# Fourteen extra 512-column products on TensorE, in three places of a four-layer decoder kernel

**Trace summary.** The page is one execution under the profiler, slowest core; times in us unless marked ns, Lnnn a source line. Parts: engine busy times, 40 slices in busy tenths (PEclk is TensorE's granted clock), DMA queues, the critical chain, the costliest instruction groups (busy, mean ns, idle before and its releaser), DMA issues. The chain is left out here.

```text
span 661.5 us, 12785 instructions
## 1 busy us (share of the span) xinstructions
PE 562.0 (85%) x4031; PEld 456.8 (69%) x4031; DVE 465.4 (70%) x2085; ACT 424.7 (64%) x1413; POOL 230.6 (35%) x363
## 2 busy tenths in 40 slices
PE   4897887998998999987789789976689998599985
PEld 4894875986995889866766676743675776456854
DVE  3978887978328558585758968896168468875587
ACT  4579356798689468984258755864168536466463
POOL 0128992416004200060044235423044334634362
PEclk9899998999999999999889959967899999699996
DMA  8800000000000000003590000000000000000000
GB/s 299 305 1 0 2 0 1 9 2 1 1 1 0 1 1 1 2 1 116 147 203 13 1 4 7 1 1 6 6 2 0 1 1 1 16 1 1 1 1 16
DMA packets 19927, 19.55 MB, mean 30 GB/s; under 512 B 3122, under 2 KB 16530, under 8 KB 19860
## 3 DMA queue, kind: packets, MB, share of 16 engines
q1 hardware_dynamic: 19812, 18.61, 10.0%
q0 software_dynamic: 48, 0.13, 0.0%
HBM read 17.82 MB, written 0.65 MB: 28 GB/s over the span
## 5 line engine op out<-in xcount | busy, mean ns | idle before, releaser
L463 ACT ACTIVATE work<-ps 128x512 f32<-128x512 f32 (+6 forms) x360 | 162.8, 493 | 103.2 <-PE ps L734 15.0
L649 PE MATMUL ps<-ctx_all,early 96*128 96x154 f32 x512 | 72.8, 295 | 1.8 <-ACT early L463 1.7
L649 PEld LDWEIGHTS ps<-ctx_all,early 96*128 96x128 f32 x512 | 68.7, 190 | 3.3 <-issue 2.0
L803 POOL TENSOR_TENSOR xb<-xs_all,late 128x128 f32<-128x128 f32 x32 | 13.7, 431 | 129.1 <-DVE xs_all L519 129.1
L519 DVE TENSOR_SCALAR xs_all<-y,stat 128x128 f32<-128x128 f32 x96 | 37.2, 389 | 29.8 <-ACT stat L463 19.6
L463 ACT ACTIVATE work<-ps,small 128x77 f32<-128x77 f32 (+1 forms) x208 | 54.4, 447 | 4.1 <-DVE small L776 2.4
L1890 POOL TENSOR_TENSOR late<-late 128x256 f32<-128x256 f32 x64 | 44.3, 730 | 30.7 <-DVE taps L1829 16.3
L490 POOL TENSOR_TENSOR stat<-stat,eps 128x1 f32<-128x1 f32 x56 | 30.9, 556 | 65.5 <-DVE stat L512 65.1
L720 PE MATMUL ps<-work,x_all 128*128 128x308 f32 x128 | 42.3, 449 | 9.8 <-ACT work L463 8.3
L776 DVE TENSOR_REDUCE small<-ps 128x4 f32<-128x308 f32 x80 | 37.0, 471 | 8.5 <-PE ps L720 7.7
L463 ACT ACTIVATE x_all<-ps 128x128 f32<-128x128 f32 x88 | 25.1, 296 | 27.6 <-PE ps L474 27.5
(11 more groups left out here) (389 smaller groups left out, 1581.9 us busy)
## 6 DMA issues: line engine op xcount, KB each, us to landing
early<-taps_by_channel SPq DMA_DIRECT2D x2, 2048.0 KB, 18.4
late<-in_l2f_gate SPq DMA_DIRECT2D x1, 640.0 KB, 4.1
late<-in_l2f_up SPq DMA_DIRECT2D x1, 640.0 KB, 5.2
late<-in_l2f_down SPq DMA_DIRECT2D x1, 640.0 KB, 6.4
x_all<-in_xT SPq DMA_DIRECT2D x1, 512.0 KB, 4.1
early<-in_l0x_wqT SPq DMA_DIRECT2D x1, 512.0 KB, 5.3
early<-in_l0x_wo SPq DMA_DIRECT2D x1, 512.0 KB, 7.0
xs_all<-in_xS SPq DMA_DIRECT2D x1, 512.0 KB, 8.0
```

The lines of the kernel that those rows point to most:

```text
L463: return nc.scalar.activation(out, src, func, **kw)
L649: last = mm(piece_at(s, heads)[:, i * 2 * SK:(i + 1) * 2 * SK], W[p + name][:, (h + i) * 128:(h + i) * 128 + 128], ctx_pair, start=True, s ...
```

**Starting point.**

- time, median of 3 runs: 665.55 us (664.12 to 666.99)
- the profiled execution's own time: 663.31 us
- its span: 661.5 us
- mean granted TensorE clock: 0.932
- busy: TensorE, VectorE, ScalarE, GpSimd: 85%, 70%, 64%, 35%

**Reference program.**

```python
# layer 1, feed-forward: both activations are quantised by a scale from the maximum over ALL samples
def _act_fake_quant(x, clip_factor):
    scale = jax.nn.sigmoid(clip_factor) * jnp.max(jnp.abs(x)) / 127.0
    return jnp.clip(_ste_round(x / scale), -128.0, 127.0) * scale
xq = _act_fake_quant(x, clip_x[0])
h = _act_fake_quant(silu(xq @ gate.T) * (xq @ up.T), clip_down[0])
y = h @ down.T
# layer 2: retention attention, then cross attention with a top-k choice over 77 context rows,
# which gives a scale and a shift (film); then a convolution over time for each channel
K = 2.0 * jnp.einsum('dn,dnl->dl', dC, powers).real
y = jnp.fft.irfft(jnp.fft.rfft(x) * jnp.fft.rfft(K).T) + x * D_skip
# layer 3: cross attention, its keys and values come from the context alone
```

**Modification.** Products that write a bank whose content is no longer needed are added on TensorE, and nothing reads them: four at the end of block B, once sample 4's product h has been read out; four before the first keys of sample 2, once ScalarE has copied sample 2's l2x.v; six at the end of block C, after the last film product.

```diff
@@ keys_pe @@
             if p == "l3x":
                 if free:
+                    if s == 2:
+                        pe.wait_ge(*E.after("l2x.vc", s))
+                        film_again(s, 4)
                     pe.wait_ge(*E.after(free, s))
                     pe.wait_ge(n, 6)
@@ after film_pe @@
+        def film_again(s, n):
+
+            for _ in range(n):
+                mm(Bk(s)[0:KP, :], M.ctx_ext[s], W["l2x_vf"], start=True, stop=True)
+
@@ block B, TensorE @@
                 E.in_turns(pe, TURNS["B"]["pe"], program)
+                pe.wait_ge(*E.after("l1f.h", 4))
+                for _ in range(4):
+                    mm(A(4), ident, q_raw[:, 0:512], start=True, stop=True)
@@ block C, TensorE @@
                 E.in_turns(pe, TURNS["C"]["pe"], program, keys=keys)
+                film_again(B - 1, 6)
```

**Outcome.** Slower: a run takes 0.95% more time than it did.

| | before | with the change |
|---|---|---|
| time, median of 15 runs each | 667.12 us (662.96 to 669.91) | 672.58 us (669.56 to 678.79) |
| ratio, with its 95% interval | | 1.0095 (1.0072 to 1.0119) |
| profiled execution: time, span | 663.31, 661.5 us | 670.62, 668.8 us |
| mean granted TensorE clock | 0.932 | 0.933 |

The kernel is slower by 0.95%, about 6.3 us. The forecast was +2.2 us with a range up to 671.5 us. The extra products did not raise the mean clock: 0.932 and 0.933.

What follows compares the result with a forecast made beforehand. TensorE was taken not to be the limit, waiting for VectorE or a barrier. Delays of 1.65, 1.4 and 1.4 us less returns of 0.8, 0.7 and 0.8 gave +2.2 us on 665.55: 667.8 us, range 660.8 to 671.5.

Steps and rivals of the forecast that it cites:

- What bounds the kernel: Where the products are added, TensorE is not the limit; it waits for VectorE or for the barrier between two stages.
- the extra products cost where they outlast a wait: At all three spots, added products delay the kernel where they outlast TensorE's wait: 1.65, 1.4 and 1.4 us.
- pay for themselves through TensorE's clock: At all three spots, added products raise TensorE's clock, at half speed after each wait; returns of 0.8, 0.7 and 0.8 us.
- The size of one product: One more 512-column product on TensorE takes 0.86 us at full clock and twice that at half clock.
- the end time of the six products: Before the convolution, TensorE ends at 466.3 us, the barrier adds about 0.86: 467.2 us, so 1.4 us later.
- The return in the convolution: Mean clock of 0.56 in 465 to 470 us becomes 1.0, giving back at most 1.8 us; 0.8 us taken.
- The first place: End of the up projection: 1.65 us of delay; folding products and first down projections at full clock return 0.8 us.
- The second place: Sample 2's keys: four products, 3.4 us, partly caught by a 1.98 us wait; 1.4 us pass on, 0.7 us come back.
- The fall of the clock only moved: After sample 2's keys, the clock's fall in 377 to 378 us probably only moves later, as too little work follows.

**Why the prediction was wrong.**

The main cause, and the largest single part: the six products at the end of block C. They are executed before the barrier ahead of the convolution, TensorE had only some 3.8 us of free time there (4.6 us between the last film product and the convolution, less 0.84 us for the barrier), and the six took 7.92 us, because they began at half clock. The gap before the convolution grew by 3.9 us in the changed kernel's trace. Cutting the six to two, with all else of the change kept, brought the ratio from 1.0095 to 1.0037; twelve there and nothing else gave 1.0131. The other part is the eight products at the first two places: alone they gave 1.0044, about 2.9 us (0.9 to 5.0 us by the interval), where +1.55 us was forecast. The stretches of work around them came out 4.7 us longer on average over nine traces; how much of that lasts to the kernel's end is not settled.

Point by point:

- What bounds the kernel, and that the extra products cost where they outlast a wait: held at all three places. That they would in part pay for themselves through TensorE's clock, 2.3 us in all, did not hold: no return is seen at the first two places on average, 0.6 us at best came back in the convolution, and the mean clock was 0.933 against 0.932. The size of one product, 0.86 us at full clock and twice that at half, held too: six more products at full clock made the gap 5.15 us longer.
- The step that failed is the end time of the six products: "with six products it ends at 466.3", 1.4 us late. It counted them at full clock, though the same forecast put a product at twice as much at half clock. It took the one trace of the kernel before for the rule, where the clock had come back to full at 455.8 us and the last film product took 1.13 us. In six of the nine executions profiled that film product took 2.08 us, half clock, and two of the six had no added product anywhere ahead of it (six and twelve products after it, nothing else added); only in the kernel before and in the two kernels with two products at the end it took 1.12 or 1.13 us. Started at half clock, the delay is 3.9 to 4.3 us and not 1.4 us; with the forecast's return of 0.8 us, the place was put at +0.6 us and is worth 3.4 to 3.9 us by the timed runs, each give or take about 3 us. One timed run stands against this: six products there and nothing else read 0.9999, with an interval up to 1.0044, though its own trace had the gap 4.3 us longer.
- The return in the convolution (0.8 us, with 1.8 us as the most): from its first product to block E it took 18.04 us before with 3.7 us at half clock, 17.48 us in the changed kernel, 18.21 us with the six alone, and 17.46 us with twelve, each of these three at full clock throughout. So 0.6 us came back at best and once nothing.
- The first place, after the up projection (1.65 us of delay, 0.8 us returned): the delay at the barrier was 1.63 us, as forecast. The return failed. In the changed kernel's trace only 0.1 us was left at 347 us, which is not typical: over all nine traces this stretch took 20.6 us on average without the four products and 23.2 us with them, so 2.6 us stay. Timed alone the place read 1.0027, with an interval from 0.9992 to 1.0061.
- The second place, before sample 2's keys (1.4 us passed on, 0.7 us returned): over the nine traces its stretch took 51.0 us without and 53.2 us with the four products, +2.1 us; timed alone it read 1.0014, with an interval from 0.9987 to 1.0041. In the changed kernel's trace TensorE's later wait caught 1.5 us and 2.0 us passed on; by 398 us 1.0 us was left. The delay went through ScalarE, which stood 3.26 us still for a key product queued behind the four, and then through GpSimd to VectorE, which waited 1.86 us. The fall of the clock only moved, from 377.3 to 381.3 us, as forecast; the 1.0 us that came back in this trace came with the clock's rise, which fell one group of products earlier in the work.
- In the one pair of traces, another 1.8 us of the 7.3 us arose in the film attention's tail, where no product was added, because the clock stayed at half (0.50 against 0.94). The same stretch, from its 16 products to the start of the last film product, took 8.3 us before, 9.2 us in the changed kernel and also 9.2 us in both kernels that had six or twelve products added only behind it, so the change isn't needed for it. 0.5 us stands ahead of every added product, and 0.4 us between 400 and 454 us has no cause that was found.

The range failed with the centre: its upper end of 671.5 us had room for the three delays at full clock, without any return, and none for a third place at half clock. A part of the distance is not the change's: the forecast stood on 665.55 us, and the kernel before measured 667.12 us beside the changed one. On 665.55 us the measured 0.95% would still be 671.9 us.

**What to carry to other kernels.**

Fill-in work ahead of a barrier is free only as far as it ends before what the barrier waits for, and it must be sized at the slow clock: here the clock was down ahead of it in six of nine traces. Two products, 3.4 us at half clock, would fit into 3.8 us; six did not. Ahead of in-order consumers, look at who waits behind the filled-in work and not only at the engine's own idle time. One trace shows one course of the clock; before a term rests on the clock at an instant, or a cost of 1 us is read from one pair of traces, look for the same work in other executions.

**What the runs showed of the hardware.**

- Unbroken work did not bring the clock back at once. In the changed kernel TensorE was busy for all of 463 to 470 us at a granted clock of 0.50, mostly with 512-column products, and the clock rose only near 470.0 us; with the six or the twelve products alone they began at 465.2 and 464.6 us and it rose near 471.1 and 470.4 us. In the kernel before, the clock came back at about 455.8 us, in a run of 128-column products with their weight loads begun at 451.71 us. What makes the difference was not tried.
- Half clock at the end came about in two ways. In the changed kernel the clock fell near 436 us and stayed at 0.50 until 470.0 us. With the six or the twelve products alone it had come back at 457.5 and 456.8 us, and fell again near 460.9 and 460.2 us, at the end of pauses of TensorE of 1.56 and 1.57 us; in the kernel before the same pause was 1.20 us, and the clock stayed up.
- The clock falls and rises at other places of the same work from one execution to the next (the last film product: 1.12 or 1.13 us in three traces, 2.08 us in six). The Trainium skill, "TensorE: Matmul & The Clock Gate", Part 1 on the clock gate, says that the window in which the gate watches activity is free-running and is not reset when a kernel starts. These traces agree with it: in four kernels that are the same up to there, the clock fell 1.9, 1.8, 0.2 and 0.2 us ahead of the same key products (those at 379.15 us in the kernel before).
- A barrier of all engines took 0.84 us on TensorE, from its last product to the first one behind it, in all three kernels where TensorE was the last to arrive before the convolution.
- The added products slowed no other engine's instructions: the mean times in the groups of the two profile pages agree within about 1%, for instance 493 and 494 ns for ScalarE's large copies. What they cost went through order and barriers.
